# A perceiver block with routed experts on one core: another order of all engines' work, expert rows in 16 bins by choice, two indirect sums in flight, and the experts' first product with its operands exchanged

## The chip, the core and the metric

The kernel runs on one core of a Trainium2 chip. The metric is device time in microseconds (us). TensorE (PE), VectorE (DVE), ScalarE (ACT) and GpSimd (POOL) each run their own instruction stream and meet through semaphores; SyncE (SP) issues most DMAs.

## The reference, cut to what matters

64 sequences of 64 rows of 256 numbers, each with a context of 256 rows, pass three layers:

```python
x = x + xattn(layernorm(x), ctx)       # A: 16 heads over 256 context rows
x = x + attn(layernorm(x), ...)        # B: linear attention, features elu(.)+1
# C: causal attention, then the experts (D)
x = x + attention(layernorm(x, ln1_w), c_attn_w, c_proj_w)
probs = softmax(xf @ router_w); rw, sel = top_k(probs, 2); rw = rw / rw.sum()
h = gelu(xf @ w1e); y_all = h @ w2e    # 8 experts, 256 -> 512 -> 256
x = x + (y_all at sel * rw).sum()      # the last residual is of layernorm's input
```

All is float32. Each of the 4096 rows goes to 2 of 8 experts: 8192 rows of expert work.

## The kernel before, in words

The 4096 rows make 32 tiles of 128 (two sequences each). In a main loop, turn n works on tile n in stage A, tile n-1 in stage B and tile n-2 in stage C (`BEHIND`); turns 4 to 30 are a hardware loop, those ahead of it and behind it are written out. The order of the work within a turn is written by hand, once for each engine, in its function `turn`: `A(a_keys, 0, 0, late=-1)` there issues a step for the next turn's tile, `late=1` for that of the turn before. `PE_STEPS`, `ACT_STEPS`, `DVE_STEPS` and `POOL_STEPS` repeat these shifts, and count the semaphores. `GROUPS` gives each product on TensorE its bank of PSUM (R, 4 banks) in that order; from it `emptied` works out which eviction a product has to wait for. G (4 banks) holds scores.

The steps that the prediction speaks of, with lines of the kernel before:

- `project_out` (L674): a stage's last product, two matmuls of 128x256. It waits for the quotient that VectorE makes in `a_out` (L1351, L1353), `b_out` (L1383, L1385, L1387) or `c_out`, from attention's numerator and denominator. `a_attend` (L764, L772), `b_attend` (L847) and `c_attend` (L926, L933) make these.
- `a_keys` (L681), two halves of one matmul of 128x512 for each of two banks; `a_values` (L691), four halves of two matmuls of 128x256.
- `b_query_features` (L818) waits for the eviction of `c_value` (L1110). Then come ScalarE's exponentials (L1150), GpSimd's `b_cap` (L548) and VectorE's `b_features` (L1375), for which `b_attend` waits.
- `b_add_bias` (L543) on GpSimd; `a_masks` (L529, L533) there makes the mask row, for which `a_scores(0)` (L714) waits.
- `fold_expert_norms` (L508) on GpSimd, once: it multiplies W1 (2 x 128x4096) by the layer norm's weight. ScalarE's DMA queue has first cleared the sorted rows (`sorted_rows`, `BLOCKS` x 128 rows of 260 numbers), then loads W1 and W2.
- `d_top`, `d_rank` (L954 to L958), `d_place`, `d_send` (L595): each row, its expert, token and weight are sent by an indirect DMA to its place in `sorted_rows`. The places are pages of 128 rows; each expert takes a new page when its last is full, so `BLOCKS` = 64 + 8 = 72.

Behind the main loop, the expert stage takes 72 blocks of 128 rows, four at a time (`ESLOTS`): SP loads a block to `xs` (L468); TensorE transposes it (L1036, 2), ScalarE evicts (L1225), TensorE multiplies by the page's expert (L1044: the rows stand still in the array, W1 moves, two matmuls of 128x512), ScalarE applies gelu (L1230), TensorE transposes 4 pieces (L1052), VectorE evicts (L1549), TensorE makes the second product (L1058, four matmuls of 128x256), VectorE scales it by the weight (L1554, L1555), and GpSimd adds it to `out` by an indirect DMA (L629):

```python
pool.wait_ge(*edve_.done(v, "y", i))
pool.indirect_dma_start(out, ..., ye[v][:, :], None, ..., compute_op=ALU.add).then_inc(result_sent[v], 16)
pool.wait_ge(result_sent[v], 16 * (i + 1))
pool.sem_inc(*epool_.tick(v, "sent"))
```

## Time and profile before

| | us |
|---|---|
| median of 3 runs (lowest, highest) | 1856.73 (1852.19, 1857.0) |
| the profiled execution: its time, its span | 1852.49, 1850.4 |
| busy in the span: PE, DVE, POOL, ACT | 1587.5, 1075.9, 627.3, 603.5 |
| mean granted clock of TensorE | 0.967 |
| from 600 to 700 us: PE, DVE, ACT, POOL busy | 92.78, 72.89, 33.50, 35.22 |
| from 1600 to 1700 us: PE, DVE, ACT, POOL busy | 89.68, 24.50, 32.40, 31.03 |

The span begins with the first instruction. The main loop's first steps run from 21 us, its last end at 1478 us; the first block of the expert stage is loaded at 1481 us. A matmul in float32 stands as two records in the trace. "Busy" of TensorE has modelled ends, so the distance from one group's start to the next one's tells better what a group costs. "Issue" as a releaser means that the profile shows nothing waited for.

### The profile page before, as it was taken

To read this page: it belongs to the slowest core of one execution; us is meant where nothing else is said; L and a number is where in the kernel's file an instruction comes from. 1 tells how busy PE (TensorE), PEld (TensorE's weight loads), DVE (VectorE), ACT (ScalarE), POOL (GpSimd) and SP (SyncE) were. 2 spreads that over 40 slices of the span, in tenths; PEclk is the share of its full clock that TensorE was granted. 3 is DMA by queue.
4 is the path that set the end of the run, shared out by engine and by line. 5 is a ranking of instruction groups with operands and counts; after the bars stand their busy time and mean duration, and the time that the engine had idled before them with its cause. 6 is when DMAs were issued, how large, how long until landed. Compare 5 with 4: busy or idle time off the path is not lost.

```text
span 1850.4 us, 65192 instructions
## 1 busy us (share of the span) xinstructions
PE 1587.5 (86%) x25111; PEld 1141.1 (62%) x25111; DVE 1075.9 (58%) x2953; ACT 603.5 (33%) x1141; POOL 627.3 (34%) x928
## 2 busy tenths in 40 slices
PE   3368899999999999999999999999997489988894
PEld 2256666666666666666666666666665356656553
DVE  2256777777767777777777767777774422222221
ACT  1123333343333333333433333333333133332331
POOL 2332333343333333333433333333333223333333
PEclk9689999999999999999999999999998699999998
DMA  8500001100000000010000000000100023333331
GB/s 300 201 17 18 26 26 34 32 24 24 24 24 24 30 24 24 24 38 29 24 24 24 24 27 27 24 24 24 42 10 11 24 50 50 60 51 54 54 49 19
DMA packets 65468, 76.13 MB, mean 41 GB/s; under 512 B 10220, under 2 KB 62316, under 8 KB 64876
## 3 DMA queue, kind: packets, MB, share of 16 engines
q1 hardware_dynamic: 44160, 38.16, 7.1%
q0 software_dynamic: 13440, 16.93, 5.3%
q10 hardware_dynamic: 7820, 20.35, 3.0%
q8 instruction: 36, 0.59, 0.1%
q14 instruction: 12, 0.10, 0.0%
HBM read 54.30 MB, written 31.74 MB: 46 GB/s over the span
## 4 chain that ended last, share of the span: by engine, by line
PE 61%; DVE 12%; DMA 10%; issue 9%; POOL 4%; ACT 2%; POOLq 1%; SPq 0%; DVEq 0%; ACTq 0%
DMA out<-ctxs,where 9%; PE R L691 6%; PE R L674 6%; PE R L764 4%; PE G L714 4%; PE R L772 4%; POOL eb L548 4%; PE R L681 3%; PE R L789 3%; PE R L1044 3%; DVE recB L1385 3%; DVE recA L1351 3%; PE R L847 3%; PE R L1058 3%; PE R L668 2%
## 5 line engine op out<-in xcount | busy, mean ns | idle before, releaser
L548 POOL TENSOR_SCALAR eb<-eb 128x512 f32<-128x512 f32 x128 | 188.7, 1490 | 251.0 <-ACT eb L1150 250.9
L629 POOL DMA_INDIRECT out<-ctxs,where x72 | 111.7, 1552 | 254.5 <-issue 228.7
L1319 DVE TENSOR_REDUCE minA<-G 128x4 f32<-128x1024 f32 x128 | 150.8, 1220 | 44.0 <-PE G L717 40.6
L1132 ACT ACTIVATE pT<-G,mask_col 128x512 f32<-128x512 f32 x256 | 155.1, 689 | 26.6 <-PE G L745 26.6
L1044 PE MATMUL R<-W,kT 128*128 x288 | 137.5, 610 | 13.2 <-ACT kT L1225 9.8
L681 PE MATMUL R<-ctxs,Wk 128*128 128x512 f32 x256 | 139.8, 629 | 1.7 <-DVE bo_b L1277 0.9
L1058 PE MATMUL R<-W,pT 128*128 x576 | 132.0, 382 | 9.8 <-DVE pT L1549 9.8
L691 PE MATMUL R<-Wv,ctxs 128*128 128x256 f32 x512 | 134.3, 386 | 0.0
L1058 PEld LDWEIGHTS R<-W,pT 128*128 128x128 f32 x576 | 108.0, 190 | 35.6 <-issue 22.6
L1549 DVE COPY pT<-G 128x512 f32<-128x512 f32 x72 | 47.9, 687 | 118.8 <-PE G L1052 118.8
L1150 ACT ACTIVATE eb<-R 128x512 f32<-128x512 f32 x128 | 75.7, 595 | 90.6 <-PE R L818 44.2
L1554 DVE COPY where<-xs 128x1 uint32<-128x1 uint32 x72 | 11.1, 154 | 152.7 <-PE R L1058 106.2
L863 PEld LDWEIGHTS R<-xTC,Wattn 128*128 128x128 f32 x512 | 72.9, 195 | 42.7 <-issue 26.6
L533 POOL COPY mask_col<-maskT 128x4 f32 (+1 forms) x32 | 6.0, 189 | 273.2 <-ACT pT L1132 273.1
L1309 DVE TENSOR_SCALAR qB<-R,bqT,hmask 128x128 f32<-128x128 f32 x128 | 43.7, 405 | 89.5 <-PE R L703 89.5
L691 PEld LDWEIGHTS R<-Wv,ctxs 128*128 128x128 f32 x512 | 88.5, 192 | 7.5 <-issue 0.5
L1044 PEld LDWEIGHTS R<-W,kT 128*128 128x128 f32 x288 | 51.0, 192 | 65.7 <-issue 65.7
L863 PE MATMUL R<-xTC,Wattn 128*128 128x128 f32 x512 | 85.5, 292 | 0.9 <-ACT xTC L1105 0.9
L1105 ACT ACTIVATE xTA<-R 128x256 f32<-128x256 f32 x32 | 12.3, 384 | 225.7 <-PE R L668 225.7
L735 PE MATMUL G<-qB,kT 32*128 32x128 f32 x2048 | 77.6, 289 | 9.0 <-ACT pT L1178 6.5
L764 PEld LDWEIGHTS R<-pT,vS 128*32 128x32 f32 x4096 | 63.4, 110 | 33.8 <-issue 30.1
L764 PE MATMUL R<-pT,vS 128*32 128x64 f32 x4096 | 83.6, 222 | 0.0
(219 smaller groups left out, 3451.4 us busy)
## 6 DMA issues: line engine op xcount, KB each, us to landing
ctxs<-in_ctx SPq DMA_DIRECT2D x64, 256.0 KB, 2.9
sorted_rows<-in_empty_row ACTq DMA_DIRECT2D x1, 9360.0 KB
xs<-sorted_rows SPq DMA_DIRECT2D x72, 130.0 KB, 2.1
W<-in_L_ffn_w ACTq DMA_DIRECT2D x2, 4096.0 KB, 52.2
x_in<-in_x SPq DMA_DIRECT2D x32, 128.0 KB, 2.3
out<-result SPq DMA_DIRECT2D x32, 128.0 KB, 2.7
mask_u<-in_mask_BxS_bf SPq DMA_DIRECT2D x32, 64.0 KB, 3.1
out<-ctxs,where POOLq DMA_INDIRECT x72, 3.8
```

The costliest lines, as they stand in the source:

```text
L548: pool.tensor_scalar(eb[r][:, :], eb[r][:, :], 1.0, None, ALU.min).then_inc(*pool_["B"].tick(f"t{w}{r}"))
L629: pool.indirect_dma_start(out, bass.IndirectOffsetOnAxis(ap=where[v][:, 0:1], axis=0), ye[v][:, :], None, bounds_check=B * SQ - 1, oob_is_ ...
L674: m = pe.matmul(bank(f"{s}.w")[:, 0:D], aT[:, c, :], w[:, c, :], start=c == 0, stop=c == C - 1)
L681: m = pe.matmul(bank(f"A.k{c2}"), Wk[:, c, c2 * P:(c2 + 1) * P], ctxs[:, c, :, :].rearrange("p b k -> p (b k)"), start=c == 0, stop=c == C ...
L691: m = pe.matmul(bank(f"A.v{b}")[:, kh * D:(kh + 1) * D], ctxs[:, c, b, kh * P:(kh + 1) * P], Wv[:, c, :], start=c == 0, stop=c == C - 1)
L735: m = pe.matmul(G[:, j, k * P:(k + 1) * P], kT[r, c, b, kh * P:(kh + 1) * P], qB[r, c, b, :, :].rearrange("p h q -> p (h q)"), start=k == ...
L764: m = pe.matmul(o[32 * j:32 * j + 32, at:at + SQ], vS[:, b, kh * NP_ + 4 * c + j, 2 * h2:2 * h2 + 2, :].rearrange("p g d -> p (g d)"), pT[ ...
L863: m = pe.matmul(bank("C.qk")[:, k * P:(k + 1) * P], Wattn[:, c, k * P:(k + 1) * P], xTC[:, c, :], start=c == 0, stop=c == C - 1)
L1044: m = pe.matmul(ebank[v][1], xTe[v][:, c, :], W1[:, c, bass.ds(expert * FF, FF)], start=c == 0, stop=c == C - 1)
L1058: m = pe.matmul(ebank[v][1][:, 0:D], hTe[v][:, f, :], W2[:, bass.ds(expert * FB + f, 1), :].rearrange("p o n -> p (o n)"), start=f == 0, s ...
L1132: act.activation(pT[:, c, k, :, :], G[:, :, k * P:(k + 1) * P], ACT.Exp, bias=mask_col[:, kh, b:b + 1], scale=-1.0).then_inc(*act_["A"].ti ...
L1319: dve.tensor_reduce(minA[:, c, g, :], G[:, g, :].rearrange("p j (b k) -> p j b k", b=2), AX.X, ALU.min).then_inc(*dve_["A"].tick(f"mx{c}{' ...
```

## The change

It has five parts.

1. **Order.** All engines' `turn` functions, the step tables and `GROUPS` are rewritten.
2. **Bins.** Places are counted for each expert and each choice (first or second) apart: 16 bins, so `BLOCKS` = 64 + 16 = 80, first choices in blocks 0 to 39 and second ones in 40 to 79. A token's row thus comes once in each half.
3. **Sums in flight.** GpSimd issues a block's sum before it waits for the sum of two blocks earlier; both are drained between the halves.
4. **First product.** VectorE copies the page's expert's W1 (128x1024) to one of two fixed buffers, and TensorE multiplies with W1 standing still and the rows moving: 8 matmuls of 128x128. What comes out needs no transposes. The eviction of the block's transpose moves from ScalarE to VectorE, and ScalarE keeps only gelu.
5. **Rank.** `d_rank` has 2 matmuls for 5.

```diff
-BLOCKS = ROWS // P + E
+
+BLOCKS = ROWS // P + TOP * E
+HALF = BLOCKS // TOP
...
+GROUPS = [("C.S", (4,), 0), ("B.xT", (2,), 0), ("B.qk", (1,), 0), ("C.rk", (2,), 1), ("A.mT0", (0,), 0),
+          ("C.mT", (0,), 0), ("A.S1", (4,), 0), ("B.kp", (0, 1), 0), ("C.v", (3,), 0), ("B.v", (2,), 0),
+          ("B.qp", (2, 3), 0), ("C.ST", (4,), 0), ("B.kv", (0, 1), 0), ("A.ST0", (4,), 0), ("B.ao", (1,), 0),
+          ("C.PV", (2, 3), 0), ("A.mT1", (0,), 0), ("A.k0", (0,), -1), ("A.ST1", (4,), 0), ("B.w", (1,), 0),
+          ("A.xT", (0,), -1), ("A.PV0", (3,), 0), ("A.q", (0,), -1), ("C.w", (2,), 0), ("A.S0", (4,), -1),
+          ("A.k1", (0,), -1), ("C.xT", (2,), -1), ("C.qk", (1,), -1), ("A.v1", (2,), -1), ("A.w", (3,), 0),
+          ("C.xT4", (2,), 0), ("A.v0", (3,), -1), ("C.rt", (2,), 0)]
+
+EPE_STEPS = ["xT", "up", "down"]
+EACT_STEPS = ["gelu"]
+EDVE_STEPS = ["w1", "xT", "y"]
 EPOOL_STEPS = ["sent"]
...
             def d_rank(n):
                 arrived(n, "C.rk", (dve_["C"], "oh"))
-                r, one, two = bank("C.rk"), ohb[:, 0:E], ohb[:, E:2 * E]
-                pe.matmul(r[:, 0:E], before[:, :], one, start=True, stop=True)
-                pe.matmul(r[:, E:2 * E], before[:, :], two, start=True, stop=False)
-                pe.matmul(r[:, E:2 * E], ones_b[:, :], one, start=False, stop=True)
-                pe.matmul(r[:, 2 * E:3 * E], ones_b[:, :], one, start=True, stop=False)
-                pe.matmul(r[:, 2 * E:3 * E], ones_b[:, :], two, start=False, stop=True).then_inc(*pe_["C"].tick("rk"))
+                r = bank("C.rk")
+                pe.matmul(r[:, 0:TOP * E], before[:, :], ohb[:, :], start=True, stop=True)
+                pe.matmul(r[:, TOP * E:2 * TOP * E], ones_b[:, :], ohb[:, :], start=True,
+                          stop=True).then_inc(*pe_["C"].tick("rk"))
 
...
-                B_(b_attend, 2)
+                B_(b_attend, 3)
                 C_(c_attend, 1)
-                B_(b_attend, 3)
+                A(a_keys, 0, 0, late=-1)
                 C_(c_attend, 2)
-                A(a_keys, 0, 0, late=-1)
+                A(a_keys, 0, 1, late=-1)
                 C_(c_attend, 3)
+                A(a_scores_t, 1)
                 B_(b_project)
-                A(a_scores_t, 1)
...
+                A(a_attend, 1, 3)
                 C_(c_query_key, 0, late=-1)
-                A(a_attend, 1, 2)
+                A(a_values, 1, 0, late=-1)
                 C_(c_query_key, 1, late=-1)
-                A(a_attend, 1, 3)
+                A(a_values, 1, 1, late=-1)
+                A(a_project)
                 C_(c_query_key, 2, late=-1)
+                C_(d_x_t)
+                C_(c_query_key, 3, late=-1)
+                A(a_values, 0, 0, late=-1)
+                C_(d_route)
                 A(a_keys, 1, 1, late=-1)
-                C_(c_query_key, 3, late=-1)
-                A(a_project)
```

In GpSimd's turn, and its sums in the expert stage:

```diff
+                A(a_masks)
+                C_(c_rstd)
+                C_(d_sum, late=1)
...
                 B_(b_cap, "k", 1)
+                B_(b_add_bias)
                 B_(b_cap, "q", 0)
                 B_(b_cap, "q", 1)
+                C_(c_keep)
                 A(a_rstd, late=-1)
-                C_(c_keep)
-                B_(b_add_bias)
                 C_(d_tag, late=1)
-                A(a_masks, late=-1)
-                C_(c_rstd, late=-1)
                 C_(d_send, late=1)
...
-            with pool.Fori(0, BLOCKS // ESLOTS) as i:
-                for v in range(ESLOTS):
-                    pool.wait_ge(*edve_.done(v, "y", i))
-                    pool.sem_inc(pool_wait_taken, 1)
-                    pool.indirect_dma_start(out, bass.IndirectOffsetOnAxis(ap=where[v][:, 0:1], axis=0), ye[v][:, :], None,
-                                            bounds_check=B * SQ - 1, oob_is_err=False,
-                                            compute_op=ALU.add).then_inc(result_sent[v], 16)
-                    pool.wait_ge(result_sent[v], 16 * (i + 1))
-                    pool.sem_inc(*epool_.tick(v, "sent"))
+
+            def e_send(i, v):
+
+                pool.wait_ge(*edve_.done(v, "y", i))
+                pool.sem_inc(pool_wait_taken, 1)
+                pool.indirect_dma_start(out, bass.IndirectOffsetOnAxis(ap=where[v][:, 0:1], axis=0), ye[v][:, :], None,
+                                        bounds_check=B * SQ - 1, oob_is_err=False,
+                                        compute_op=ALU.add).then_inc(result_sent[v], 16)
+
+            def e_sent(i, v):
+                pool.wait_ge(result_sent[v], 16 * (i + 1))
+                pool.sem_inc(*epool_.tick(v, "sent"))
+
+            def e_turn(i):
+                e_send(i, 0)
+                if not (isinstance(i, int) and i % (HALF // ESLOTS) == 0):
+                    e_sent(i - 1, 2)
+                e_send(i, 1)
+                if not (isinstance(i, int) and i % (HALF // ESLOTS) == 0):
+                    e_sent(i - 1, 3)
+                e_send(i, 2)
+                e_sent(i, 0)
+                e_send(i, 3)
+                e_sent(i, 1)
+
+            for half in range(TOP):
+                start, end = half * (HALF // ESLOTS), (half + 1) * (HALF // ESLOTS)
+                e_turn(start)
+                with pool.Fori(start + 1, end) as i:
+                    e_turn(i)
+
+                e_sent(end - 1, 2)
```

The expert stage on TensorE, ScalarE and VectorE:

```diff
+            def e_xT(i, v):
+                pe.wait_ge(block_loaded[v], 16 * (i + 1))
+                pe.wait_ge(*edve_.done_before(v, "y", i))
+                pe.sem_inc(pe_wait_taken, 1)
+                for c in range(C):
+                    t = pe.transpose(ebank[v][0][:, c * P:(c + 1) * P], xs[v][:, c * P:(c + 1) * P], ident[:, :])
+                t.then_inc(*epe_.tick(v, "xT"))
+
+            def e_up(i, v):
+
+                pe.wait_ge(*edve_.done(v, "xT", i))
+                pe.wait_ge(*eact_.done_before(v, "gelu", i))
+                pe.sem_inc(pe_wait_taken, 1)
+                for f in range(FB):
                     for c in range(C):
...
-                def e_hT(v):
-                    pe.wait_ge(*eact_.done(v, "gelu", i))
-                    for f in range(FB):
-                        t = pe.transpose(ebank[v][0][:, f * P:(f + 1) * P], he[v][:, f * P:(f + 1) * P], ident[:, :])
-                    t.then_inc(*epe_.tick(v, "hT"))
-
-                def e_down(v, expert):
-                    pe.wait_ge(*edve_.done(v, "hT", i))
-                    for f in range(FB):
-                        m = pe.matmul(ebank[v][1][:, 0:D], hTe[v][:, f, :],
-                                      W2[:, bass.ds(expert * FB + f, 1), :].rearrange("p o n -> p (o n)"),
-                                      start=f == 0, stop=f == FB - 1)
-                    m.then_inc(*epe_.tick(v, "down"))
-
-                e_xT(0)
...
+                        m = pe.matmul(ebank[v][1][:, f * P:(f + 1) * P], w1e[v % 2][:, c, f * P:(f + 1) * P],
+                                      xTe[v][:, c, :], start=c == 0, stop=c == C - 1)
+                m.then_inc(*epe_.tick(v, "up"))
+
+            def e_down(i, v):
+                expert = pe.value_load(meta[v][0:1, 0:1].bitcast(U32), min_val=0, max_val=E - 1)
+                pe.wait_ge(*eact_.done(v, "gelu", i))
+                for f in range(FB):
+                    m = pe.matmul(ebank[v][0][:, D:2 * D], hTe[v][:, f, :],
+                                  W2[:, bass.ds(expert * FB + f, 1), :].rearrange("p o n -> p (o n)"),
+                                  start=f == 0, stop=f == FB - 1)
+                m.then_inc(*epe_.tick(v, "down"))
+
+            def e_turn(i, last=False):
+                e_up(i, 0)
+                e_xT(i, 2)
+                e_up(i, 1)
+                e_down(i, 0)
+                e_xT(i, 3)
+                e_up(i, 2)
+                e_down(i, 1)
+                if not last:
+                    e_xT(i + 1, 0)
+                e_up(i, 3)
+                e_down(i, 2)
+                if not last:
+                    e_xT(i + 1, 1)
+                e_down(i, 3)
...
+                    act.wait_ge(*epe_.done_before(v, "down", i))
+                    act.sem_inc(act_wait_taken, 1)
+                    act.activation(hTe[v][:, :, :].rearrange("p f t -> p (f t)"), ebank[v][1],
+                                   ACT.Gelu).then_inc(*eact_.tick(v, "gelu"))
...
+            def e_in(i, v, before):
+
+                dve.wait_ge(block_loaded[v], 16 * (i + 1))
+                dve.wait_ge(*before)
+                dve.sem_inc(wait_taken, 1)
+                expert = dve.value_load(xs[v][0:1, D:D + 1].bitcast(U32), min_val=0, max_val=E - 1)
+                dve.tensor_copy(w1e[v % 2], W1[:, :, bass.ds(expert * FF, FF)]).then_inc(*edve_.tick(v, "w1"))
+                dve.wait_ge(*epe_.done(v, "xT", i))
+                dve.tensor_copy(meta[v][:, :], xs[v][:, D:XW])
+                dve.tensor_copy(xTe[v][:, :, :].rearrange("p c t -> p (c t)"), ebank[v][0][:, 0:D]).then_inc(*edve_.tick(v, "xT"))
+
+            def e_y(i, v):
+                dve.wait_ge(*epe_.done(v, "down", i))
+                dve.wait_ge(*epool_.done_before(v, "sent", i))
+                dve.tensor_copy(where[v][:, :], meta[v][:, 1:2].bitcast(U32))
+                dve.tensor_scalar(ye[v][:, :], ebank[v][0][:, D:2 * D], meta[v][:, 2:3], None,
+                                  ALU.mult).then_inc(*edve_.tick(v, "y"))
+
```

Three places of the new order.

TensorE in a steady turn, ahead of B's `project_out` (`Wout,aTB`); `qpS,kvs` is `b_attend`, `pT,v3S` and `pT,ones_p` are `c_attend`, `ctxs,Wk` is `a_keys`, `qB,kT` is `a_scores_t(1)`. Before:

```order
L847 MATMUL R<-qpS,kvs 32x64 x8
L933 MATMUL R<-pT,ones_p 32x128 x8
L679 ISA
L663 ISA
L681 MATMUL R<-ctxs,Wk 128x512
L933 MATMUL R<-pT,ones_p 32x128 x8
L663 REGISTER_ALU
L674 MATMUL R<-Wout,aTB 128x256 x2
L663 REGISTER_ALU
L735 MATMUL G<-qB,kT 128x128 x16
```

Now:

```order
L872 MATMUL R<-qpS,kvs 32x64 x8
L951 MATMUL R<-pT,v3S 32x64 x16
L704 ISA
L688 ISA
L706 MATMUL R<-ctxs,Wk 128x512
L958 MATMUL R<-pT,ones_p 32x128 x8
L706 MATMUL R<-ctxs,Wk 128x512
L958 MATMUL R<-pT,ones_p 32x128 x8
L688 REGISTER_ALU
L760 MATMUL G<-qB,kT 128x128 x16
L688 REGISTER_ALU
L699 MATMUL R<-Wout,aTB 128x256 x2
```

Behind the last `b_attend` there stood one half of `a_keys` and two parts of `c_attend` ahead of the product; now there stand both halves, three parts of `c_attend`, and `a_scores_t(1)`.

TensorE, ahead of A's `project_out` (`Wo,aTA`); `pT,ones_p` is the last of `a_attend`, `xTC,Wattn` is `c_query_key`, `Wv,ctxs` is `a_values`. Before:

```order
L772 MATMUL R<-pT,ones_p 32x128 x8
L863 MATMUL R<-xTC,Wattn 128x128 x2
L681 MATMUL R<-ctxs,Wk 128x512
L863 MATMUL R<-xTC,Wattn 128x128 x2
L663 REGISTER_ALU x2
L674 MATMUL R<-Wo,aTA 128x256 x2
```

Now:

```order
L797 MATMUL R<-pT,ones_p 32x128 x8
L688 ISA
L688 REGISTER_ALU
L888 MATMUL R<-xTC,Wattn 128x128 x2
L716 MATMUL R<-Wv,ctxs 128x256 x2
L888 MATMUL R<-xTC,Wattn 128x128 x2
L716 MATMUL R<-Wv,ctxs 128x256 x2
L688 REGISTER_ALU
L699 MATMUL R<-Wo,aTA 128x256 x2
```

The cover was two parts of `c_query_key` and a half of `a_keys`; it is now two parts of `c_query_key` and two halves of `a_values`.

GpSimd near the start: `W<-W,ln2T` is `fold_expert_norms`, `mask_row` and `mask_col` are `a_masks`, `mvA` and `mvB` the norms of A and B. Before:

```order
L512 TENSOR_TENSOR mvA<-mvA,mhalf 128x1
L529 TENSOR_SCALAR mask_row<-mask_u 128x512
L533 COPY mask_col<-maskT 128x4
L508 TENSOR_SCALAR W<-W,ln2T 128x4096 x2
L512 TENSOR_TENSOR mvB<-mvB,mhalf 128x1
L522 TENSOR_TENSOR xresA<-x_in,bo_b 128x256
```

Now:

```order
L513 TENSOR_TENSOR mvA<-mvA,mhalf 128x1
L509 TENSOR_SCALAR W<-W,ln2T 128x4096 x2
L530 TENSOR_SCALAR mask_row<-mask_u 128x512
L534 COPY mask_col<-maskT 128x4
L513 TENSOR_TENSOR mvB<-mvB,mhalf 128x1
L523 TENSOR_TENSOR xresA<-x_in,bo_b 128x256
```

The masks of tile 1 stood ahead of the fold of W1 and now stand behind it.

## Rows read from the trace of the kernel before

**Rows 1.** Busy us in 100 us (PE, PEld, DVE, ACT, POOL), clock, DMA share, GB/s
```profile
600.00:700.00 100.00, 92.78 (x1692) 68.59 (x1681) 72.89 (x199) 33.50 (x66) 35.22 (x59) 1.00 0.08 25
```

**Rows 2.** The page: DMA rate by slice (40 slices of 46 us); a costly group
```profile
GB/s 300 201 17 18 26 26 34 32 24 24 24 24 24 30 24 24 24 38 29 24 24 24 24 27 27 24 24 24 42 10 11 24 50 50 60 51 54 54 49 19
...
L629 POOL DMA_INDIRECT out<-ctxs,where x72 | 111.7, 1552 | 254.5 <-issue 228.7
```

**Rows 3.** Waits of TensorE, 400 to 1300 us: waiter, releaser, total us, times, longest
```profile
PE R L674 <- DVE aTB L1387: 24.9, 21, 1.2
PE R L674 <- DVE aTA L1353: 14.0, 21, 0.7
PE R L847 <- DVE qpS L1375: 13.5, 21, 0.6
```

**Rows 4.** Timeline of TensorE, one turn: start us, us, what [idle before, releaser]
```profile
927.48 1.13 PE L681 MATMUL R<-ctxs,Wk 128*128 128x512 f32 x2
...
930.17 1.13 PE L674 MATMUL R<-Wout,aTB 128*128 128x256 f32 x4 [1.18 <-DVE aTB L1387]
```

**Rows 5.** Timeline of VectorE in the same turn
```profile
927.44 0.43 DVE L1383 TENSOR_SCALAR recB<-R 128x256 f32<-128x256 f32 x1 [1.05 <-PE R L847]
...
929.68 0.42 DVE L1387 TENSOR_TENSOR aTB<-R,recB 128x256 f32<-128x256 f32 x1
```

**Rows 6.** Timeline of GpSimd in the same turn
```profile
920.92 2.93 POOL L548 TENSOR_SCALAR eb<-eb 128x512 f32<-128x512 f32 x2 [0.75 <-ACT eb L1150]
...
924.70 0.80 POOL L543 TENSOR_TENSOR xresB<-xa,bout_b 128x256 f32<-128x256 f32 x1
```

**Rows 7.** Timeline of all engines near the start
```profile
78.85 21.22 POOL L508 TENSOR_SCALAR W<-W,ln2T 128x4096 f32<-128x4096 f32 x2 [0.34 <-DMA W<-in_L_ffn_w]
...
80.38 1.15 PE L714 MATMUL G<-kT,qB 32*128 32x256 f32 x16
...
101.51 0.69 PE L668 MATMUL R<-ident,xnB 128*128 128x128 f32 x2 [11.78 <-DVE xnB L1295]
```

**Rows 8.** Timeline of TensorE in the expert stage, steady part
```profile
1615.82 3.69 PE L1044 MATMUL R<-W,kT 128*128 x8 [0.44 <-ACT kT L1225]
1619.36 0.60 PE L1036 MATMUL G<-ident,xs 128*128 128x128 f32 x4
1619.79 0.60 PE L1052 MATMUL G<-ident,pT 128*128 128x128 f32 x4
...
1624.63 3.62 PE L1058 MATMUL R<-W,pT 128*128 x16
1628.08 1.04 PE L1052 MATMUL G<-ident,pT 128*128 128x128 f32 x8
```

**Rows 9.** Timeline of TensorE, drain and first expert blocks
```profile
1418.77 1.14 PE L789 MATMUL R<-xTB,Wqkv 128*128 128x128 f32 x8
1419.74 0.22 PE L892 MATMUL R<-ident_b,nmC 128*128 128x128 bf16 x1
...
1485.20 5.18 PE L1044 MATMUL R<-W,kT 128*128 x8 [0.57 <-issue]
```

**Rows 10.** Groups by line and form, whole span: busy us, mean ns
```profile
L1058 PEld LDWEIGHTS R<-W,pT 128*128 128x128 f32 x576 | 108.0, 190 | 35.6 <-issue 22.6
```

**Rows 11.** Timeline of GpSimd, expert stage
```profile
1627.48 1.57 POOL L629 DMA_INDIRECT out<-ctxs,where  x1 [4.00 <-issue]
```

**Rows 12.** Timeline of VectorE, expert stage
```profile
1620.43 0.69 DVE L1549 COPY pT<-G 128x512 f32<-128x512 f32 x1 [3.90 <-PE G L1052]
...
1628.37 0.15 DVE L1554 COPY where<-xs 128x1 uint32<-128x1 uint32 x1 [1.18 <-PE R L1058]
1628.44 0.47 DVE L1555 TENSOR_SCALAR ctxs<-R,xs 128x256 f32<-128x256 f32 x1
```

**Rows 13.** Timeline of VectorE in the set-up: a copy from SBUF to SBUF
```profile
17.35 0.28 DVE L1254 COPY bvR<-bvT 128x256 f32<-128x256 f32 x1
```

**Rows 14.** Timeline of the end of the span: the last indirect sum
```profile
1843.59 1.55 POOL L629 DMA_INDIRECT out<-ctxs,where  x1 [2.17 <-issue]
```

334 lines of the change are left out of this document (140 added, 194 removed).

## The prediction

> **What bounds the kernel now.** I read the busy times by stretch first: TensorE is busy 93% of a steady stretch of the main loop, VectorE 73%, at the full clock [rows 1]; in the expert stage it is 90% and 25% (the table above). So TensorE sets the pace, and the time is its work plus its gaps. Three views then say where gaps are.
>
> The waits of TensorE over 900 us of main loop (21 turns) [rows 3]: it waits 24.9 us for aTB ahead of B's last product, 14.0 us for aTA ahead of A's, 13.5 us for the query features, 1.19, 0.67 and 0.64 us a turn. In one turn [rows 4] B's product starts at 930.17 after 1.18 idle, with one half of a_keys as the main cover.
>
> The expert stage has a second bound beside TensorE. GpSimd's indirect sum takes 1.55 us to issue, and behind it GpSimd stands idle 228.7 us in all before 69 of the 72 sums, 3.3 us each: the landing that the code waits for [rows 2]. 1.55 + 3.3 = 4.87 us a block, 72 x 4.87 = 350. And the sums lag: the last one is issued at 1843.59, and the span ends 6.8 later [rows 14]. Dense, TensorE needs less: up 3.54 for two blocks, transposes 0.43 for two blocks, down 3.45 for two [rows 8], and about 0.44 a block for the four transposes of the hidden layer (twice 0.43/2): 1.77 + 0.22 + 1.73 + 0.44 = 4.15 us.
>
> At the start TensorE waits for GpSimd, which folds W1 from 78.85 for 21.22 us once W1 has landed; B's first transpose starts only at 101.51 [rows 7].
>
> **The change, part by part.**
>
> *Order, steady turns.* B's product now has two halves of a_keys, three parts of c_attend and a_scores_t(1) behind the last b_attend. What it waits for on VectorE is one chain of 2.66 us, from 927.44 to the end of the row at 929.68 [rows 5]. The second half of a_keys alone adds 1.1 of cover [rows 4] to a wait of 1.19, and one more part of c_attend and a_scores_t(1) add the rest and more. The wait goes. A's product has 2.2 us on VectorE to cover: the same reciprocal and multiply, 2.66 less the first row's 0.43 [rows 5]. It gets two halves of a_values in place of one of a_keys; each is two matmuls of 128x256, the form of the row at 930.17, about 1.0 [rows 4], more than the 0.67 waited. VectorE is free for it, since only one of the two maximum reductions and none of the statistics stand ahead of a_out now. That wait goes too. 29 turns x (1.19 + 0.67) = 53.9 us.
> The wait for the query features stays. It hangs on GpSimd's four caps in a row, and the last two start at 920.92; b_add_bias, 0.80 us, now runs between the pairs [rows 6], where GpSimd waited 0.75 us for ScalarE anyway: +0.1 a turn, +3. The other moves I costed at nothing after following each bank's last eviction through the new turn; the closest are the first half of a_keys (VectorE's maxA), c_query_key (ScalarE's xTC) and c_max_t (VectorE's maxA and parts), each within 0.2 us of its product. I give them 0.1 a turn together, +3. d_rank loses three short matmuls, -0.1 a turn, -3. Moving TensorE between whole-array and tiled products less often may give a little; I leave it out. What is late next is the eviction of the values before b_query_features, unchanged: the last of B's and C's value product still stands right ahead of it. Sum: **-51** (-20 if half of the closest three turn into waits of 1 us; -62 at best, with the tiled products).
>
> *Order, start.* a_masks of tile 1 moves behind the fold on GpSimd. a_scores(0) of tile 1, at 80.38 before, has to wait for it. W1 lands later as well: the clear of the sorted rows grows by 8 x 128 x 260 x 4 B = 1.06 MB, at 300 GB/s as in the first slice [rows 2] +3.5. So the fold ends near 78.9 + 3.5 + 21.2 = 103.6, the masks near 104. From a_scores(0) to B's first transpose lie the maximum, the rest of a_attend, a_out, the product, the residual and its norm: 11 to 12 us by the same steps in a turn (VectorE's chain of 2.2 [rows 5] is one of them). 104 + 11.5 = 115.5 for 101.51 [rows 7]; one half of a_values is by then already done, -1. **+13** (0 if I misjudge what the fold holds up, +20 at the lower clock).
>
> *Drain.* The last tile's chain through B, C and the placing has the same links; **0** (-5 to +5). d_place has the same number of steps less one; its tensors are twice as wide but tiny.
>
> *Expert stage.* There are 8 more blocks, whose rows are empty but cost the same. TensorE per block: transposes 0.22, down 1.73 [rows 8], and 8 matmuls of 128x128 with W standing. The nearest row is b_query_key, same form: four in 1419.74 - 1418.77 = 0.97 us, 0.243 each [rows 9], so 1.94; with 0.05 for changes between kinds, 3.95 to 4.15, I take 4.02. The four transposes of the hidden layer (0.44) are gone and the first product costs 0.17 more.
> VectorE must keep up. Per block: the copy of 128x1024 from SBUF. Its bounds: by the copy of 128x256 in SBUF, 0.28 [rows 13], of which some 0.15 is fixed as in a copy of one element [rows 12], 0.15 + 4 x 0.13 = 0.67; by the copy of 128x512 from PSUM, 0.69 [rows 12], 0.15 + 2 x 0.54 = 1.23. The row from SBUF is the nearer, so 0.7. Then the rows' last four columns 0.15, the transposed block about 0.4, where 0.15 and y 0.47 [rows 12], the value load (not shown; 0 to 1.3, the last from the 1.26 us between the second transpose and the first up at 1485.20 [rows 9]): 2.0 to 3.7 us for TensorE's 4.02. The order leaves room too: the copy for block v starts when up of block v-2 is done, with up and down of others (3.7) between. Hidden. Without that cover each block would cost the excess.
> Sums: two in flight give (1.55 + 3.3)/2 = 2.4 to 4.87 a block; at anything under 4.0 they are hidden and no longer lag behind at the end.
> Before, from the first up at 1485.20 [rows 9] to the end of the span at 1850.4: 365.2. Now 80 x 4.02 = 322, +2 for the first products at the lower clock (5.18 for 3.69 in two blocks, [rows 8, 9]), +1 for y, +6.8 for the last sum [rows 14]: 332. I add 5 for waits that I don't see: **-28** (-36 to +20, the latter with 4.6 a block).
>
> A rule of the Trainium skill speaks against part 4. In the trace, VectorE's tiny copy at 1628.37 takes 0.15 us inside GpSimd's issue of a sum from 1627.48 to 1629.05 [rows 11, 12], so issuing a sum does not hold up every copy. The SBUF page of the Trainium skill (SBUF — State Buffer, "SBUF: two separate sides") says that a float32 copy from SBUF to SBUF on VectorE takes a port pair for itself and that GpSimd then cannot write descriptors for a DMA of its own. By that rule each sum's issue grows by up to the copy, 0.7 to 1.2. Worked out from rows: a pair of sums would take (1.55 + 1.2 + 3.3)/2 = 3.0 a block, still under 4.02, so it changes nothing here unless it also works the other way round, which is the fifth case below.
>
> **The sum.** 1852.5 - 51 + 13 + 0 - 28 = 1786.5, against the profiled execution's own time. The median of the three runs lies 4 us above it; I say **1787**.
>
> **The rivals.**
> - *Two products as the loads go.* TensorE loads W in two steps of 190 ns for a float32 matmul [rows 10]; if these don't overlap when each matmul has only 128 columns, it is 0.38 each, 3.04 for up and 5.0 a block. Against it stands the 0.243 of [rows 9]. Half of that, or VectorE's copy late by 0.5, gives 4.5: +38, **1825**. 0.16.
> - *The main loop keeps its time.* VectorE is 73% busy; if one of the moved steps is late by what was saved, the turn stays as long: +51, **1838**. For it: margins of 0.1 to 0.5 us. Against: I find none that closes a circle. 0.07.
> - *The start costs nothing*, the work is made up while the fold runs: **1774**. 0.06.
> - *The change doesn't do what it says:* the second sum doesn't overlap with the first, its landing takes twice as long, and the period stays 4.87: 80 x 4.87 = 390 for 322, +67, **1854**, the same as before. The first sum's landing grows only with traffic, so I doubt it. 0.04.
> - *Slower:* GpSimd's issue of a sum and VectorE's copy of 128x1024 shut each other out. The sum of block v is issued just when VectorE has made y and turns to the next copy; VectorE then needs 1.55 + 1.23 + 0.15 + 0.4 + 0.15 + 0.47 + 1.3 = 5.25, and the wait on TensorE's down is added in part: 5.4 a block, 80 x (5.4 - 4.02) = +110, **1897**. It decides from 4.85 a block, where 80 x 0.83 eats the 66 us won. For it: a sum's issue and the copy do meet. Against: [rows 11, 12], where a small copy met one and lost nothing. 0.05.
>
> **How the numbers follow.** The forecast has 0.62, its own range is 1765 to 1810. Faster by over 0.3% (about what a measurement of this kernel tells from no change, 5.6 us): 0.62 + 0.16 + 0.07 + 0.06 = 0.91; within: 0.04; slower: 0.05. The range that leaves out 2 in 10 takes in the case of 4.5 a block and half of the next: **1762 to 1830**.
>
> **What would show it.** The waits for aTB and aTA should be gone from TensorE's list, that for the query features near 0.7 a turn, and a turn some 1.75 us shorter. GpSimd's mask row of tile 1 should come behind the fold, near 104, and B's first transpose near 115. In the expert stage a group of 8 up matmuls should take 1.95, sums should come every 4.0, and VectorE's copy 0.7. I am wrong if sums come every 4.5 or more, if TensorE shows new waits for W in the copied buffers, or if a wait for maxA or xTC appears in each turn.

## The result, and the profile after

| | before | after |
|---|---|---|
| median, us (lowest, highest, runs) | 1856.67 (1852.19, 1857.0, 4) | 1739.05 (1736.23, 1741.67, 4) |
| ratio, 95% interval | | 0.9371, 0.9347 to 0.9396 |
| span of the profiled execution | 1850.4 | 1739.7 |
| mean granted clock of TensorE | 0.967 | 0.964 |

The forecast was 1787 us, with a range of 1762 to 1830. The kernel is faster, as forecast, but by 118 us instead of 70, and the time lies below the range.

Three marks cut both spans into stretches: the first and the last of C's short products for the maxima (`c_max_t`, one a tile, bf16, nmC), and the first `up` of the experts.

| stretch | before | after | change | forecast |
|---|---|---|---|---|
| start, to the first `c_max_t` | 146.9 | 155.6 | +8.7 | +13 |
| to the last `c_max_t`, 31 turns | 1305.8 | 1232.7 | -73.1 | -51 |
| to the first `up` | 32.5 | 33.1 | +0.6 | 0 |
| to the end of the span | 365.2 | 318.4 | -46.8 | -28 |

**The main loop.** The windows of the kernel after, one of the main loop and one of the expert stage (busy us of PE, PEld, DVE, ACT and POOL, each with its number of instructions, then the granted clock, the DMA share and GB/s):

```profile
600.00:700.00 100.00, 95.33 (x1898) 70.20 (x1897) 75.33 (x213) 40.28 (x78) 42.45 (x71) 1.00 0.09 31
1450.00:1550.00 100.00, 98.71 (x678) 91.23 (x677) 42.45 (x133) 24.31 (x33) 46.95 (x27) 1.00 0.40 68
```

TensorE is busy 95.3 of 100 us where it was 92.8 [rows 1], in the experts 98.7 where it was 90. Its waits from 400 to 1300 us (us in total, number, longest):

```profile
PE R L872 <- DVE qpS L1388: 15.7, 23, 0.7
PE R L843 <- ACT v L1134: 15.1, 23, 0.7
PE G L760 <- ACT pT L1202: 5.0, 23, 0.2
```

These are 23 turns. The lines for aTB and aTA of [rows 3] are gone. The query features (L872) take 0.68 a turn, and the values ahead of b_query_features (L843) 0.66. All waits together fell from 3.27 to 1.56 us a turn. But the steady turn fell by more, from 42.33 to 40.08, 2.26 us (distance of `c_max_t` to `c_max_t`). The rest, 0.55, is in the distances between starts. TensorE's timeline of the new turn where B's product stands (start, us, engine, line, tiles; idle before it in brackets):

```profile
936.62 1.12 PE L706 MATMUL R<-ctxs,Wk 128*128 128x512 f32 x2
937.68 0.45 PE L958 MATMUL R<-pT,ones_p 64*32 64x128 f32 x16
938.06 1.17 PE L760 MATMUL G<-qB,kT 32*128 32x128 f32 x32
939.16 1.13 PE L699 MATMUL R<-Wout,aTB 128*128 128x256 f32 x4
940.13 0.38 PE L693 MATMUL R<-ident,xnA 128*128 128x128 f32 x2
```

Read it by the distance of starts. B's product (939.16) waits for nothing: two halves of a_keys (L706), three parts of c_attend (the last two L958) and a_scores_t (L760) stand where one half and two parts stood. It costs 0.97, behind a tiled product (one that uses the array in smaller pieces, such as 32*128) and ahead of a whole-array one (128*128). In the kernel before, a tiled one came next, and it cost 1.06:

```profile
970.87 0.45 PE L933 MATMUL R<-pT,ones_p 64*32 64x128 f32 x16
972.50 1.13 PE L674 MATMUL R<-Wout,aTB 128*128 128x256 f32 x4 [1.18 <-DVE aTB L1387]
973.56 1.17 PE L735 MATMUL G<-qB,kT 32*128 32x128 f32 x32
```

A's product, in the kernel after and then in the kernel before, tells something else:

```profile
912.77 1.03 PE L699 MATMUL R<-Wo,aTA 128*128 128x256 f32 x4
913.63 0.61 PE L888 MATMUL R<-xTC,Wattn 128*128 128x128 f32 x4
914.08 0.38 PE L693 MATMUL R<-ident,rows 128*128 128x128 f32 x2
```

```profile
945.80 0.61 PE L863 MATMUL R<-xTC,Wattn 128*128 128x128 f32 x4
947.08 1.13 PE L674 MATMUL R<-Wo,aTA 128*128 128x256 f32 x4 [0.67 <-DVE aTA L1353]
948.04 0.38 PE L668 MATMUL R<-ident,rows 128*128 128x128 f32 x2
```

Its neighbours are whole-array products in both. Behind its wait it took 0.96 and now takes 0.86. And the group ahead of the wait stands with 947.08 - 0.67 - 945.80 = 0.61 where the same four records take 0.45 (914.08 - 913.63): the trace counts a wait only from the modelled end of the last matmul. Ahead of B's wait it is 972.50 - 1.18 - 970.87 = 0.45 where 0.38 is needed (938.06 - 937.68). So the two waits cost 0.16 + 0.10 + 0.07 = 0.33 us a turn more than the list says, and all of it went with them.

Added up by distances, a turn's work without its listed waits fell from 39.06 to 38.51 us, 0.55: 0.33 at the two waits, 0.09 for d_rank, and 0.13 for all else that moved. In the rows of a turn, changes between whole-array and tiled products (counted one way) go from 26 to 24.

**The start.** GpSimd and TensorE of the kernel after; they answer to [rows 7]:

```profile
79.46 21.22 POOL L509 TENSOR_SCALAR W<-W,ln2T 128x4096 f32<-128x4096 f32 x2 [28.04 <-DMA W<-in_L_ffn_w]
100.76 0.62 POOL L530 TENSOR_SCALAR mask_row<-mask_u 128x512 bf16<-128x512 uint8 x1
```

```profile
101.59 2.09 PE L739 MATMUL G<-kT,qB 32*128 32x256 f32 x16 [23.64 <-issue]
...
114.98 0.41 PE L693 MATMUL R<-ident,xnB 128*128 128x128 f32 x2 [0.58 <-issue]
```

The fold of W1 starts at 79.46, the mask row follows it at 100.76, a_scores(0) of tile 1 waits 23.64 us for it, and B's first transpose comes at 114.98, 13.5 later than before (101.51). The first `c_max_t` comes only 8.7 later: from B's first transpose to it are 40.6 us where 45.4 were.

**The expert stage.** TensorE, ScalarE, VectorE and GpSimd in the same few blocks:

```profile
1602.13 0.38 PE L1059 MATMUL G<-ident,xs 128*128 128x128 f32 x2
1602.35 1.95 PE L1069 MATMUL R<-kT,Wattn 128*128 128x128 f32 x16
1604.13 1.89 PE L1077 MATMUL G<-W,pT 128*128 x8
1605.86 0.38 PE L1059 MATMUL G<-ident,xs 128*128 128x128 f32 x2
...
1609.81 1.95 PE L1069 MATMUL R<-kT,Wattn 128*128 128x128 f32 x16
1611.98 1.99 PE L1077 MATMUL G<-W,pT 128*128 x8 [0.21 <-ACT pT L1251]
...
1617.54 0.38 PE L1059 MATMUL G<-ident,xs 128*128 128x128 f32 x2
```

```profile
1609.94 1.28 ACT L1251 ACT_TABLE_LOAD   x1 [4.85 <-PE R L1069]
```

```profile
1610.82 0.69 DVE L1568 COPY Wqkv<-W 128x1024 f32 x1 [2.08 <-issue]
```

```profile
1609.62 1.98 POOL L631 DMA_INDIRECT out<-ctxs,where  x1 [0.30 <-issue]
...
1620.04 1.55 POOL L631 DMA_INDIRECT out<-ctxs,where  x1 [2.98 <-issue]
```

```profile
L631 POOL DMA_INDIRECT out<-ctxs,where x80 | 139.3, 1741 | 179.9 <-DVE ctxs L1577 147.7
```

From transpose to transpose, 1602.13 to 1617.54, are four blocks: 3.85 us each. The 8 up products take 1604.13 - 1602.35 = 1.78, the second product 1.73, the transposes 0.22: 3.73. The other 0.12 is one wait in every round of four blocks, at 1611.98: ScalarE loads a table for 1.28 us ahead of the round's first gelu, and TensorE waits for this gelu. The list counts 0.21 for it (4.1 us in the whole stage); by distances it is 0.39 (1611.98 - 1609.81 - 1.78), and the second product behind it takes 1.83 for 1.73, 0.49 a round together. No run here takes the load away. VectorE's copy of 128x1024 takes 0.69. GpSimd now waits mostly for VectorE's y (147.7 of 179.9 us), no longer for the landing, against the 228.7 of 254.5 of [rows 2]. The last sum is issued at 1732.39, and the span ends 7.3 later.

### The profile page after: what moved, and what is told of

The parts are those of the page before. It is cut to its first block and busy times, and to the rows that moved or that the text cites. A ratio compares the mean times of both kernels' runs of the same rounds, so it can differ in the third digit from the quotient of the medians.

```text
span 1739.7 us, 67377 instructions
## 1 busy us (share of the span) xinstructions
PE 1568.1 (90%) x25799; PEld 1214.1 (70%) x25799; DVE 1094.5 (63%) x3105; ACT 570.5 (33%) x1061; POOL 665.0 (38%) x937
## 5 line engine op out<-in xcount | busy, mean ns | idle before, releaser
L631 POOL DMA_INDIRECT out<-ctxs,where x80 | 139.3, 1741 | 179.9 <-DVE ctxs L1577 147.7
L706 PE MATMUL R<-ctxs,Wk 128*128 128x512 f32 x256 | 150.7, 674 | 17.3 <-DMA ctxs<-in_ctx 16.3
L1077 PE MATMUL G<-W,pT 128*128 x640 | 153.2, 382 | 4.3 <-ACT pT L1251 4.3
L1077 PEld LDWEIGHTS G<-W,pT 128*128 128x128 f32 x640 | 115.4, 190 | 20.4 <-issue 8.0
L513 POOL TENSOR_TENSOR mvB<-mvB,mhalf 128x1 f32<-128x1 f32 x32 | 20.0, 626 | 247.3 <-DVE mvB L1304 247.3
L739 PE MATMUL G<-kT,qB 32*128 32x256 f32 x1024 | 75.2, 408 | 25.2 <-issue 23.6
L1251 ACT ACTIVATE pT<-R 128x512 f32<-128x512 f32 x80 | 47.8, 597 | 137.6 <-PE R L1069 134.8
L1364 DVE RECIPROCAL recA<-R 128x256 f32<-128x256 f32 x32 | 56.2, 1757 | 47.4 <-PE R L797 47.4
L1139 ACT ACTIVATE kT<-R,bkT 128x512 f32<-128x512 f32 x64 | 43.8, 685 | 126.7 <-PE R L706 126.7
L760 PE MATMUL G<-qB,kT 32*128 32x128 f32 x2048 | 76.5, 286 | 9.1 <-ACT pT L1202 6.6
L1144 ACT ACTIVATE vS<-R 128x512 f32<-128x512 f32 x64 | 38.2, 597 | 134.7 <-PE R L716 134.7
L797 PE MATMUL R<-pT,ones_p 128*32 128x128 f32 x2048 | 81.8, 278 | 0.0
```

Source lines behind the costliest of these rows:

```text
L631: pool.indirect_dma_start(out, bass.IndirectOffsetOnAxis(ap=where[v][:, 0:1], axis=0), ye[v][:, :], None, bounds_check=B * SQ - 1, oob_is_ ...
L706: m = pe.matmul(bank(f"A.k{c2}"), Wk[:, c, c2 * P:(c2 + 1) * P], ctxs[:, c, :, :].rearrange("p b k -> p (b k)"), start=c == 0, stop=c == C ...
L739: pe.matmul(G[:, j, b * SK:(b + 1) * SK], qB[r, c, b, :, :].rearrange("p h q -> p (h q)"), kT[r, c, b, :], start=b == 0, stop=False)
L760: m = pe.matmul(G[:, j, k * P:(k + 1) * P], kT[r, c, b, kh * P:(kh + 1) * P], qB[r, c, b, :, :].rearrange("p h q -> p (h q)"), start=k == ...
L797: m = pe.matmul(o[32 * j:32 * j + 32, at:at + P], ones_p[:, 2 * h2:2 * h2 + 2, :].rearrange("p g d -> p (g d)"), pT[:, c, kh:4:2, j, h2 * ...
L1077: m = pe.matmul(ebank[v][0][:, D:2 * D], hTe[v][:, f, :], W2[:, bass.ds(expert * FB + f, 1), :].rearrange("p o n -> p (o n)"), start=f == ...
```

## The experiments

Unless it says otherwise, each is the kernel after with one edit; "below the kernel after" compares medians (1739.05), each measured against the kernel before in its own round, so that differences under some 4 us say little. Spans and rows are of its profiled execution.

### The order alone

The kernel before, with the functions `turn`, the step tables and `GROUPS` of the kernel after; its bins, ranks and expert stage stay.

> The kernel before with the changed kernel's order on all engines and its staging of banks; eight bins, 72 blocks, the expert stage and the ranks as before. Theory: the 73 us that the main loop lost come from the order alone, less 3 for d_rank, whose three short matmuls stay; the start costs the same 8 to 9: span 1850 - 70 + 9 = 1789, a turn 39.9. Rival: part of the main loop's gain belongs to the bins by choice (the placing on VectorE, the ranks on TensorE): then a turn stays at 40.4 or more and the span at 1805 or more. The expert stage from the first up to the end keeps 365.

Measured: 1792.39 us, ratio 0.9654 (0.9624 to 0.9684), span 1791.3. A steady turn is 40.16, the first `c_max_t` at 153.4, the expert stage 365.2, as before. Its waits are those of the kernel after:

```profile
PE R L844 <- DVE qpS L1372: 15.5, 23, 0.7
PE R L815 <- ACT v L1107: 15.3, 23, 0.7
PE G L732 <- ACT pT L1175: 5.0, 23, 0.2
```

So 2.17 of the 2.26 us a turn are the order's, the first theory; the other 0.09 go with the wider bins and d_rank's three short products, whose rows account for 0.06 to 0.08. Between the first and the last `c_max_t` it lost 65.6 of the 73.1; beyond 31 x 0.09 some 5 us are left, 3.3 of them in the last two turns (69.5 us against 66.2) and the rest in the first three (126.4 against 124.6). I did not follow them. W1's fold starts at 79.47 here too, with the old clear of 72 blocks.

### The expert stage, one part at a time

The first product as before, with 80 blocks and the sums in flight:

```diff
-EPE_STEPS = ["xT", "up", "down"]
+EPE_STEPS = ["xT", "up", "hT", "down"]
...
-w1e = [w[:, :, :].rearrange("p c n -> p (c n)")[:, 0:C * FF].rearrange("p (c n) -> p c n", c=C) for w in (Wqkv, Wattn)]
+he = [pTf[:, v * FF:(v + 1) * FF] for v in range(ESLOTS)]
```

and the loops of TensorE, ScalarE and VectorE of the kernel before.

> The changed kernel with the first product as before (hidden layer made in rows, four transposes, no copy of W1), but 80 blocks and sums in flight together. Theory: with the sums off the path TensorE sets the pace with its dense work of 4.15 us a block (up 1.77, transposes 0.22 and 0.44, down 1.73), so 80 x 4.15 + 9 = 341 from the first up to the end, 23 above the changed kernel's 318: span 1763. Rival: the waits for ScalarE's and VectorE's evictions, 0.3 to 0.5 us a block in the kernel before, are the loop's own and stay: 4.6 a block, 377, span 1799; then turning the product round is what removes them.

Measured: 1798.55 us, ratio 0.9692 (0.9668 to 0.9715), span 1796.0; 378.4 us from the first up to the end. My theory fell, the rival was right: in 300 us TensorE waits 20.6 us for ScalarE's and VectorE's evictions, with no sum in its way.

```profile
PE R L1067 <- ACT kT L1248: 11.3, 32, 0.4
PE R L1081 <- DVE pT L1572: 9.3, 17, 0.5
```

And the sums one by one:

```diff
             def e_turn(i):
-                e_send(i, 0)
-                if not (isinstance(i, int) and i % (HALF // ESLOTS) == 0):
-                    e_sent(i - 1, 2)
...
+                for v in range(ESLOTS):
+                    e_send(i, v)
+                    e_sent(i, v)
```

> The changed kernel, but GpSimd waits for each sum to land before it issues the next, as before. Theory: the sums then set the pace with an issue of 1.6 to 1.75 and a landing of 3.3, 4.9 to 5.05 us a block, and the last one lags: 80 x 4.97 + 9 = 407 for 318, +88, span 1828, TensorE waits about 1.1 us a block. Rival: the sums were never the bound, TensorE's product was: +0 to +20.

Measured: 1825.39 us, ratio 0.9838 (0.9813 to 0.9863); 403.4 us from the first up to the end, 85 more than the kernel after: the theory. TensorE's waits, and the sum's line on the page:

```profile
PE R L1059 <- DVE kT L1561: 42.6, 37, 1.6
```

```profile
L631 POOL DMA_INDIRECT out<-ctxs,where x80 | 125.3, 1567 | 278.7 <-issue 256.2 <-DMA out<-ctxs,where 19.3 <-DVE kT L1561 3.3
```

The wait is entered under VectorE's kT, the transposed block: VectorE's queue is in order, and y of an earlier block stands in it and waits for a sum. GpSimd is idle 256.2 us with nothing but the landing to wait for. TensorE's listed waits come to 0.8 us a block for the 1.1 expected.

The four cells, in us a block ((stretch from the first up to the end - 8) / blocks; the 8 are the last sum and y):

| | first product as before | turned round |
|---|---|---|
| sums one by one | 4.96 (72 blocks, 365.2) | 4.94 (80 blocks, 403.4) |
| sums in flight | 4.63 (80 blocks, 378.4) | 3.88 (80 blocks, 318.4) |

With the sums one by one, turning the product round brings nothing: the block keeps 4.95, and every block more costs as much. With the old product, the sums in flight bring 0.33 a block, and the 8 blocks of the 16 bins cost more than that, 8 x 4.63 = 37: 378 for 365. Together the two take 47 off the stage.

### The masks of tile 1 ahead of the fold

```diff
                 if isinstance(n, int) and n == FIRST["C"]:
+                    A(a_masks)
                     fold_expert_norms()
...
-                A(a_masks)
+                else:
+                    A(a_masks)
```

> The changed kernel with the mask row of tile 1 made ahead of GpSimd's fold of W1 instead of behind it. Theory: a_scores(0) of tile 1 no longer waits for the fold; what waits for it next is B's normalisation, as in the kernel before: B's first transpose goes from 114.98 to about 103 to 106 and the span is 9 us shorter, 1731. Rival: the whole start hangs on the fold in another way (the first weights, C's first steps) and the wait only moves: within 2 us of the changed kernel.

Measured: 1731.17 us, ratio 0.9322 (0.9302 to 0.9343), 8 below the kernel after. B's first transpose starts at 102.20, a little ahead of the 103 to 106 expected, and the first `c_max_t` at 143.6, 12 earlier. The start's price was the place of a_masks, as forecast.

### What a change between kinds of product costs

Behind the last block, TensorE alone, with nothing to wait for (`whole`: four products of 128x128 in float32 over the whole array; `tiled`: sixteen of 128 deep and 32 wide; `small`: one bf16 product). It ran once:

```diff
+            for k in range(24):
+                whole(k)
+            for k in range(24):
+                tiled(k)
+            for k in range(24):
+                whole(k)
+                tiled(k)
+            for k in range(24):
+                whole(k)
+                small(k)
```

> The changed kernel with four rows of products behind its last block, all on TensorE alone and with nothing to wait for: 24 groups of four whole-array products of 128x128, 24 groups of sixteen tiled ones (128 deep, 32 wide), then 24 times a whole group and a tiled group in turn, then 24 times a whole group and one short bf16 product. Theory: a change from whole-array to tiled products and back costs 0.2 to 0.3 us together at the full clock, so the third row takes 5 to 7 us more than the first and second together; a bf16 product between whole-array ones costs only its 0.03 to 0.06. Rival: changes cost nothing and the 0.55 us a turn of dense work has another source: the third row equals the sum of the first two within 1 us.

```profile
1730.53 21.68 PE L1109 MATMUL R<-xTC,Wattn 128*128 128x128 f32 x192 [0.73 <-DVE ctxs L1604]
1752.14 21.17 PE L1114 MATMUL R<-xTA,ones_p 128*32 128x128 f32 x768
1773.23 1.16 PE L1109 MATMUL R<-xTC,Wattn 128*128 128x128 f32 x8
...
1823.62 1.16 PE L1109 MATMUL R<-xTC,Wattn 128*128 128x128 f32 x8
...
1847.67 0.22 PE L1118 MATMUL R<-ident_b,nmC 128*128 128x128 bf16 x1
```

```profile
1774.00:1823.00 49.00, 49.00 (x940) 1.00 0.01 2
```

By distances: 24 whole groups take 21.61 us, 0.90 each; 24 tiled ones 21.09, 0.88 each; in turn a pair takes (1823.62 - 1773.23) / 24 = 2.10. A change there and back costs 2.10 - 1.78 = **0.32 us**, at the full clock (the last row: granted clock 1.00, which is the level of 2.4 GHz). A short bf16 product behind a whole group costs (1847.67 - 1823.62) / 24 - 0.90 = 0.10, its own time included, more than the 0.03 to 0.06 that I expected. The excess of the third row over the first two is 24 x 0.32 = 7.7 us, slightly above the 5 to 7 expected. The third row also writes two banks of PSUM in turn, where the first two keep to one each; so does the fourth, whose whole excess is 0.10, so this can't be the 0.32.

### One change of kind less, and one more

```diff
                 A(a_keys, 0, 0, late=-1)
-                C_(c_attend, 2)
                 A(a_keys, 0, 1, late=-1)
+                C_(c_attend, 2)
                 C_(c_attend, 3)
```

> The changed kernel with the two halves of a_keys (0) side by side instead of one part of c_attend between them, so one change of kind there and back is gone in each turn. Theory: a turn is 0.2 to 0.3 shorter, 31 turns 6 to 9 us, span 1732; every product that waits keeps its cover, since only work of equal length changes places. Rival: no change (within 2 us), if the kinds cost nothing.

Measured: 1728.70 us, ratio 0.9310 (0.9284 to 0.9335), 10 below the kernel after. A steady turn is 39.71, 0.37 shorter, more than the 0.2 to 0.3 expected, and the waits are the same three with the same totals. By distances the two halves of a_keys take 0.20 less and the tiled parts of c_attend beside them 0.16 less.

```diff
+                B_(b_project)
                 A(a_scores_t, 1)
-                B_(b_project)
                 A(a_x_t, late=-1)
```

> The changed kernel with B's product back ahead of a_scores_t(1). Its input needs 3.07 us behind the last part of b_attend (the cover of 1.89 and the wait of 1.18 in the kernel before); the two halves of a_keys and three parts of c_attend alone give 3.3 us. Theory: no wait for aTB comes back, but one change of kind there and back is added: a turn 0.2 to 0.3 longer, +6 to +9 us. Rival: it was a_scores_t(1) that covered the wait: aTB is waited for 0.9 us a turn, +28 us or more.

Measured: 1746.55 us, ratio 0.9407 (0.9381 to 0.9433), 7 above. A turn is 40.22, 0.14 longer, about half of what I expected. By distances B's product takes 0.09 more and a_x_t behind it 0.06; the tiled a_scores_t(1), which stands between them now, takes no more than before. So here only the whole-array side pays. Nothing waits for aTB: TensorE's list holds the three waits of the kernel after and no other (15.7, 15.2 and 5.0 us).

So a_scores_t(1), which the prediction counted as cover, wasn't needed for it. Its new place was worth a change of kind, 0.14 us a turn.

### Is VectorE's copy hidden, and does it hold up the sums?

```diff
+                spare = vS[:, v % 2, :, :, :].rearrange("p k g d -> p (k g d)").rearrange("p (c n) -> p c n", c=C)
+                dve.tensor_copy(spare, W1[:, :, bass.ds(expert * FF, FF)])
                 dve.tensor_copy(w1e[v % 2], W1[:, :, bass.ds(expert * FF, FF)]).then_inc(*edve_.tick(v, "w1"))
```

> The changed kernel with VectorE's copy of the expert's W1 (128x1024, in SBUF) made a second time into a tile that nothing reads, for every block. Theory: VectorE is 42 per cent busy there and each block has slack, so the copy is hidden: +0 to +5 us; but a sum's issue on GpSimd meets a copy more often and its mean rises from 1.74 to 1.9 to 2.2 us. Rival: VectorE has no slack in each block, the transposed block comes later and TensorE waits: +0.3 to +0.7 us a block, +24 to +56. A second rival: the issue of a sum keeps 1.74 and its growth from 1.55 has nothing to do with the copy.

Measured: 1740.60 us, ratio 0.9378 (0.9350 to 0.9405): no difference. VectorE is 58.8% busy and TensorE still 98.5%. The copy is hidden with room for another. The size of the issue was missed: its mean is 1706 ns, not longer than the 1741 of the kernel after, while some of the copies grew. VectorE and GpSimd at one such meeting, and the line of the sums:

```profile
1608.18 0.91 DVE L1569 COPY vS<-W 128x1024 f32 x1 [1.50 <-issue]
1609.01 0.68 DVE L1570 COPY Wqkv<-W 128x1024 f32 x1
```

```profile
1607.54 1.64 POOL L631 DMA_INDIRECT out<-ctxs,where  x1 [0.89 <-DVE ctxs L1579]
```

```profile
L631 POOL DMA_INDIRECT out<-ctxs,where x80 | 136.4, 1706 | 183.3 <-DVE ctxs L1579 155.4 <-issue 27.0 <-DMA out<-ctxs,where 0.9
```

Three means tell the same from the other side: 1552 ns without such a copy [rows 2], 1557 in the kernel with the old product and its sums in flight, 1741 with the copy. In the rows of the kernel after, the sum at 1620.04, which meets no copy, takes 1.55, and the one at 1609.62, with a whole copy (1610.82) inside it, 1.98. The SBUF page of the Trainium skill (SBUF — State Buffer, "SBUF: two separate sides") says that GpSimd can't write its DMA's descriptors during a float32 copy in SBUF on VectorE; the trace agrees in that the issue grows. Which of the two loses depends here on where the copy begins: 1.20 us into the issue, the sum lost 0.43 and the copy nothing; 0.64 us in, the copy lost 0.22 and the sum, in whose last part the second copy began, 0.09. Most of the 80 issues in the kernel after begin 0.3 to 0.55 us behind the start of a copy and take 1.58 to 1.82; the copy keeps its 0.69 there.

### What the kernel can still lose

Three further edits, the first two by themselves and then on top of each other. W1's fold on ScalarE, in the gap ahead of c_x_t's copy:

```diff
+                if isinstance(n, int) and FIRST["C"] < n <= FIRST["C"] + C:
...
+                    c = n - FIRST["C"] - 1
+                    act.activation(W1[:, c, :], W1[:, c, :], ACT.Identity, scale=ln2T[:, c:c + 1]).then_inc(folded, 1)
                 C_(c_x_t)
```

> The changed kernel with W1's norm folded on ScalarE, one of its two blocks in each of the turns 2 and 3 ahead of c_x_t's copy, where ScalarE waits 6.3 us a turn for TensorE; GpSimd's wait for the cleared rows goes one turn later. Theory: the start hangs on GpSimd's fold alone; without it B's first transpose comes at 89 to 92 for 114.98, and the span is 20 to 25 us shorter than the changed kernel's, of which moving the masks alone gave 8. Rival: the first turns are bound by the landing of the weights and by their unfilled pipeline, and no more than the masks' 8 to 10 comes.

Measured: 1714.95 us, ratio 0.9241 (0.9221 to 0.9262), 24 below the kernel after. ScalarE folds each half in 3.7 us, and B's first transpose starts at 89.48:

```profile
89.48 0.41 PE L686 MATMUL R<-ident,xnB 128*128 128x128 f32 x2 [0.56 <-issue]
```

```profile
113.21 3.73 ACT L1218 ACTIVATE W<-W,ln2T 128x4096 f32<-128x4096 f32 x1
```

Four changes of kind less in a turn:

```diff
                 A(a_query, late=-1)
-                A(a_attend, 0, 2)
                 C_(c_project)
+                A(a_attend, 0, 2)
...
-                A(a_attend, 1, 2)
                 C_(c_x_t, late=-1)
+                A(a_attend, 1, 2)
...
                 B_(b_value)
+                C_(c_causal_t)
                 B_(b_query_features)
```

with a_keys as in the run above; `c_causal_t` is the bf16 part of c_scores_t.

> The changed kernel with TensorE's turn written so that four changes of kind there and back are gone: the two halves of a_keys (0) side by side (0.36 a turn, measured alone), c_project right behind a_query, c_x_t ahead of the last two parts of a_attend, and the four causal bf16 products of c_scores_t ahead of b_query_features, where TensorE waits 0.66 for the values. Theory: 0.36 + 2 x 0.32 + 0.32 and up to 0.3 of the wait, so 1.3 to 1.6 a turn, 40 to 50 us: span 1690 to 1700. Rival: the two products moved forward by 0.6 us find aTC and xnC not ready and wait for it: then only 0.7 to 0.9 a turn comes, and a wait for aTC or xnC stands in TensorE's list.

Measured: 1716.86 us, ratio 0.9250 (0.9230 to 0.9271), 22 below the kernel after, about half of what I expected. A turn is 39.17, 0.91 shorter. The waits tell where the rest went (400 to 1280 us, 23 turns):

```profile
PE R L872 <- DVE qpS L1391: 20.7, 23, 0.9
PE G L760 <- ACT pT L1205: 10.1, 23, 0.4
PE G L923 <- DVE minA L1335: 8.7, 23, 0.4
```

Neither aTC nor xnC is waited for, so the rival was wrong in its place, though right in that waits eat a part. The values' wait of 0.66 is gone, but 0.38 is waited for minA in its place, 0.22 more for A's scores, 0.22 more for the query features: waits rose by 0.16, and the work fell by 1.07, 0.27 for each change. (39.17 is the turn as it mostly runs; two of the 26 took 40.5.)

> Both at once. Theory: they act in different stretches (start and steady turns) and add up: the sum of the two gains, 60 to 75 us below the changed kernel. Rival: the first turns have a bound of their own and the sum falls short by 5 or more.

Measured: 1691.83 us, ratio 0.9128 (0.9102 to 0.9154), 47 below the kernel after, the sum of 24 and 22.

Then the wait that is the longest now, for the query features: the fourth cap goes from GpSimd to VectorE.

```diff
-                B_(b_cap, "q", 1)
...
+                dve.tensor_scalar(eb[1][:, :], eb[1][:, :], 1.0, None, ALU.min).then_inc(*dve_["B"].tick("tq1"))
```

> The kernel with the fold on ScalarE and fewer changes of kind, and the last of GpSimd's four caps (1.48 us each) made by VectorE instead, ahead of its two rows of query features, where VectorE waits 0.65 and 0.76 us for GpSimd. Theory: b_attend waits 0.9 us a turn for the last cap's features; with the cap on VectorE (about 0.4 us) they are ready 0.7 to 0.9 earlier, the wait goes, and a turn loses 0.5 to 0.9: 15 to 27 us below the 1691.8 of the kernel with the first two, 1665 to 1677. Rival: the wait only moves to the next link of the ring (aTB, or the values of A) and less than 8 us comes.

Measured: **1666.44 us**, ratio 0.8985 (0.8965 to 0.9005), 73 below the kernel after and 25 below the one with two edits. A turn is 38.51.

```profile
913.12 0.41 DVE L1395 TENSOR_SCALAR eb<-eb 128x512 f32<-128x512 f32 x1
```

```profile
PE G L752 <- ACT pT L1197: 11.9, 23, 0.5
PE R L864 <- issue: 3.7, 22, 0.2
```

VectorE caps in 0.41 us where GpSimd takes 1.5. The wait for the query features (L864) is down from 0.90 to 0.17 a turn; that for A's scores (L752) is up from 0.44 to 0.52.

## Why the prediction was wrong in size

**Right.** The waits for aTB and aTA went, and those for the query features and the values stayed within 0.1 of the trace of before: my sum for waits was 1.86 less 0.2, and 1.71 was measured. The start came by the chain that I named: 79.46, 100.76 and 114.98 for 78.9 + 3.5, 104 and 115. In this, two errors cancelled by luck: the fold began only 0.6 later for the 3.5 of the longer clear (and 0.6 later with the old clear too, in the run of the order alone), and from the masks to B's first transpose it took 14.2 for 11.5. B's transpose came 13.5 later, as forecast; that the first `c_max_t` came only 8.7 later was made up behind it, which I had not counted. The copy took 0.69, the sums left the path, and the port case stayed small: a sum's issue went from a mean of 1.55 to 1.74, inside the 0.7 to 1.2 allowed, and off the path. d_rank gave the 0.09 forecast.

**The steps that failed in the main loop** are two in the sum of the steady turns: a term whose mechanism was right and whose size was not, and one that was named and put at nothing.

- The waits were priced as the list gives them, "29 turns x (1.19 + 0.67)". They cost more: by distances the two waits took 0.33 us a turn beyond it, the groups ahead of them 0.16 and 0.07 and A's product behind its wait 0.10. The listed waits themselves fell by 1.71 for the 1.66 of my sum.
- Changes between whole-array and tiled products "may give a little; I leave it out". All that moved, apart from the waits and d_rank, gave a net 0.13 a turn, with one change there and back less in it. I can't say how much of the 0.13 is that change. The trace showed before that there is a price: half of a_keys took 0.86 between whole-array products and 1.06 between tiled ones. The bench puts a change there and back at 0.32, the turn with one less at 0.37, with one more at 0.14, with four less at 0.27 each; so it isn't one constant, and in none of the four is it nothing.

Over 26 steady turns these make the turn 2.26 shorter for my 1.76: 13 us of the miss. The other 9 are at the ends. The first three turns gave 7.3 and the last two 6.8, where my 29 turns leave 3 x 1.76 = 5.3 for them. I had put the drain at 0 from the steps behind the last `c_max_t` alone, which is true of these (+0.6); why the last two turns gave 6.8 stays open. Main loop: 22 of the miss.

**Two terms were mis-sized** in the expert stage. A matmul of 128x128 was priced at 0.243, from four in 0.97 us in [rows 9]; bf16 products stand on both sides of these four, and the bench shows that one adds 0.10. In the block it costs 1.78 / 8 = 0.22, so the block took 3.85 and not 4.02: 80 x 0.17 = 13.6. And the 5 us "for waits that I don't see" did not come on top: the one wait there is, behind ScalarE's table load, costs 0.12 a block, and that is already in the 3.85 and is as much as the 0.13 that my 4.02 left beside its products. Together 19 of the miss.

**The mechanism behind part 4** I had by half. I counted what it removes on TensorE (0.44 for 0.17 more). The run with the old product shows that it also removes a round through ScalarE, TensorE and VectorE whose waits stay when the sums are out of the way: 4.63 a block, where the dense sum gives 4.15. Of these 0.48, the waits of 20.6 in 300 us are 0.32 as listed. The other 0.16 lies at the same waits, by the same reading as for A's product above: in the rows of a round of four blocks of that run, 1603.55 to 1621.99, the three waits are listed as 0.44, 0.27 and 0.54, but by distances they are 0.60, 0.43 and 0.70, and the product behind each takes about 0.1 longer, together some 0.2 a block.

By stretches: -22 in the main loop, -19 with the experts, -4 at the start, +0.6 in the drain, -45 for spans of -110.7 against -66.

Not settled: why an extra change costs 0.14 in one place and a removed one 0.37 in another (the rows say only that the tiled side paid in the one and not in the other), and some 5 us in the first three and the last two turns between the order alone and the kernel after.

## What to carry to other kernels

Where TensorE is over 90% busy, read the distances between starts of the same product in front of different neighbours: what differs is a price that no list of waits shows, and that an order can save. Price a wait by the same distances too: here two listed at 1.86 us a turn gave back 2.19. Two parts that both sit on one bound must be costed together, and tried together: here one alone brought nothing a block, the other lost 13 us with its bins, and the two gained 47. A short job on a slow engine (a fold of 21 us, a cap of 1.5) should be asked for on each engine that waits nearby.

## What the runs showed of the hardware that was not expected

- A change from whole-array float32 products to tiled ones and back cost 0.32 us in the bench, next to 0.90 and 0.88 for the groups themselves; a bf16 product behind float32 ones 0.10.
- A wait of TensorE cost more than the trace lists: 0.07 to 0.16 us ahead of it, since it is counted from the modelled end of the last matmul, and 0.10 in the product behind it (0.96 for 0.86, 1.83 for 1.73), though not in B's.
- In the expert stage of the kernel after, ScalarE loads a table (1.28 us) once in every four blocks, though it does nothing but gelu there; TensorE waits for the gelu behind it.
- A float32 copy of 128x1024 in SBUF on VectorE (0.69 us) and the issue of an indirect DMA on GpSimd (1.55) stretch each other when they meet: 1.98 for the issue, or 0.91 for the copy, by where in the issue the copy begins.
- ScalarE scaled 128x4096 in SBUF by a column in 3.73 us, where GpSimd took 21.2 for two, 10.6 each.
